# Expert stage of a two-layer kernel: gate and up products transposed, with placed weights as TensorE's stationary operand

## The chip, the cores and the metric

The kernel runs as one program on one core of one Trainium2 chip. The metric is the device time of one execution, in microseconds (us). Engines are named as in the profile: PE is TensorE (PEld its weight loads), DVE is VectorE, ACT is ScalarE, POOL is GpSimd, SP is the sync engine, which here only issues DMAs.

## The reference

Two layers over 8 batches of 512 tokens with 128 features, all in f32. Each layer adds an attention branch and a feed-forward branch to its input; the change touches only the feed-forward branch of the first layer, a top-1 mixture of 8 experts of 352 hidden units:

```
xn = layernorm(x)                                  # 4096 tokens, 128 features
routing = argmax(xn @ router_w.T)                  # one of E = 8 experts per token
for e in range(E):
    xe = where(routing == e, xn, 0)
    g = xe @ gate_w[e].T                           # 128 -> 352
    u = xe @ up_w[e].T                             # 128 -> 352
    y += where(routing == e, (silu(g) * u) @ down_w[e].T, 0)   # 352 -> 128
x = x + attention_0(xn) + y
xn = layernorm(x)
x = x + attention_1(xn) + fp4_feed_forward(xn)     # its three weights are quantised once
```

## The kernel before

Four phases follow each other with a barrier of all engines between them (each is a block of the program): the tokens (normalise, project, route), the attention of layer 0, the experts, and the second layer. In the profile they lie at about 0 to 41, 41 to 448, 448 to 558 and 558 to 829 us.

Routing gives every token a slot in a list sorted by expert (tokens_sorted in DRAM, which is cleared first and filled during attention). Each expert's part of the list is padded to whole blocks of 128 slots, so a block of 128 tokens has one expert; the number of each block's expert lies in the tile EB. 4096 tokens make 32 full blocks; with 8 experts the padding adds some. BLOCKS is 40 here. All experts' weights lie in SBUF in the tile WALL, 1152 columns per expert: gate (384, of which 352 used), up (384) and down (3 x 128).

The expert stage is expert_phase, lines 530 to 747. Its loop over the 40 blocks is written out in rounds of four, and the order on each engine is fixed by hand. For block b:

- SP loads the block's tokens into one of four buffers (load, line 572), four blocks ahead, and stores results (store, line 576).
- PE turns the tokens (turn, line 597: features onto partitions), one block ahead. ACT copies the turned tokens from PSUM to the tile b_XBT (line 656).
- PE makes gate and up (gate_up, line 613): the turned tokens are the stationary operand, the expert's weights are the moving one, 352 columns each, read out of WALL at an address in a register. The result has tokens on partitions.
- ACT makes silu of the gate (line 661), DVE multiplies it with up into b_HX (line 691).
- Down sums over hidden units, so these must lie on partitions. PE turns the hidden block in three pieces (turn_hidden, line 622, into one PSUM bank, HB), and DVE copies them to b_HT (lines 685 and 686).
- PE makes down as three accumulated products (line 631) into one bank, YBK; ACT copies the result to b_YB (line 666).

PE's order for a block b is: turn(b+1), gate_up(b), turn_hidden(b-1), down(b-2). DVE's is: product(b), copy_hidden(b-1). At the head of each round PE's sequencer reads the numbers of the experts of the blocks that it will need into registers (load_experts, line 603): four values in the first round, six in each later one. Semaphores are named for what they count: x_copied, gu_made, silu_done, h_made, h_turned, h_copied, y_made, y_copied.

DVE also quantises the second layer's weights here (quantise_weights, lines 701 to 733): 16 steps, one behind each block from 8 to 23, each waited for.

Of the kernel before, what the change touches and what calls it, by code (L numbers as in the profile page):

```python
# [10 lines left out]
ALU = mybir.AluOpType  # L11
ACT = mybir.ActivationFunctionType
AX = mybir.AxisListType
ds = bass.ds

P = 128
NB, S, D = 8, 512, 128
TOK = NB * S
TPB = S // P
NT = NB * TPB  # L20
# [3 lines left out]
E, I = 8, 352  # L24
IC = 3
IP = IC * P
IR = I - (IC - 1) * P
# [5 lines left out]
RANK = 8  # L33
LORA = 2.0
VW = H * 9
BLOCKS = NT + E
SLOTS = BLOCKS * P
BLK = 16
LN_EPS = 1e-5
# [64 lines left out]
def wait(eng, s, count):  # L104

    if not (isinstance(count, int) and count <= 0):
        eng.wait_ge(s, count)
# [422 lines left out]
def expert_phase(nc, ctx, A, g):  # L530
# [3 lines left out]
    sem, sb = g['sem'], g['sb']  # L534
    XB = sb("b_XB", [P, 4, D])
    XBT = sb("b_XBT", [P, 2, P])
    SG = sb("b_SG", [P, 2, I])
    HX = sb("b_HX", [P, 2, I])
    HT = sb("b_HT", [P, 2, IP])
    YB = sb("b_YB", [P, 4, D])  # L540
    x_in = [sem("b_x_in%d" % k) for k in range(4)]
    y_out = [sem("b_y_out%d" % k) for k in range(4)]
    turned, x_copied, gu_made, silu_done, h_made, h_turned, h_copied, y_made, y_copied = (sem("b_" + n) for n in (
        'turned', 'x_copied', 'gu_made', 'silu_done', 'h_made', 'h_turned', 'h_copied', 'y_made', 'y_copied'))
    TB, GB, UB, HB, YBK = 0, 2, 4, 6, 7
    quant_stepped = sem("b_quant_stepped")
    g.update(fp4_units=ARENA[:, 0:FW])
    ROUNDS = BLOCKS // 4

    def in_rounds(eng, body, begin=None):  # L550

        def one_round(i):
            if begin:
                begin(i)
            for k in range(4):
                body(4 * i + k, k, i)

        for i in range(ROUNDS):
            one_round(i)

    def first_blocks(b, n):
        return isinstance(b, int) and b < n

    def last_blocks(b, n):
        return isinstance(b, int) and b >= BLOCKS - n

    with nc.Block() as block:
        @block.sync
        def _(sp):
            def load(b, lane):  # L570
                wait(sp, turned, b - 3)
                sp.dma_start(XB[:, lane, :], XS[ds(b * P, P), :]).then_inc(x_in[lane], 16)

            def store(b, lane):
                sp.wait_ge(y_copied, b + 1)
                sp.dma_start(YS[ds(b * P, P), :], YB[:, lane, :]).then_inc(y_out[lane], 16)

            def body(b, lane, q):
                if not last_blocks(b, 4):
                    load(b + 4, lane)  # L580
                if not first_blocks(b, 2):
                    store(b - 2, (lane - 2) % 4)

            for k in range(4):
                load(k, k)
            in_rounds(sp, body)
            for b in (BLOCKS - 2, BLOCKS - 1):
                store(b, b % 4)
            for lane in range(4):
                sp.wait_ge(y_out[lane], 16 * ROUNDS)  # L590

        @block.tensor
        def _(pe):
            def turn(b, lane, q):
                pe.wait_ge(x_in[lane], 16 * (q + 1))
                wait(pe, x_copied, b - 1)
                nc.tensor.transpose(PS[:, TB + lane % 2, 0:P], XB[:, lane, :], ident[:, :]).then_inc(turned, 1)

            experts = {}

            def load_experts(i):
                before = 0 if isinstance(i, int) and i == 0 else 2
                _, values = nc.values_load_multi_w_load_instructions(
                    EB[0:1, ds(4 * i - before, 4 + before)], engines=[mybir.EngineType.PE], min_val=0, max_val=E - 1,
                    skip_runtime_bounds_check_because="VectorE clamps a block's expert to the last one")
                experts.update(zip(range(-before, 4), values))

            def gate_up(b, lane):
                e, par = experts[lane], lane % 2
                pe.wait_ge(x_copied, b + 1)  # L610
                wait(pe, h_made, b - 1)
                for bank, k in ((GB, 0), (UB, IP)):
                    mm = nc.tensor.matmul(PS[:, bank + par, 0:I], XBT[:, par, :],  # L613
                                          WALL[:, ds(e, 1), k:k + I].rearrange("p a i -> p (a i)"), start=True, stop=True)
                mm.then_inc(gu_made, 1)

            def turn_hidden(b, par):
                pe.wait_ge(h_made, b + 1)
                wait(pe, h_copied, b)
                for c in range(IC):  # L620
                    w = P if c < IC - 1 else IR
                    tr = nc.tensor.transpose(PS[0:w, HB, c * P:(c + 1) * P], HX[:, par, c * P:c * P + w], ident[:, :])
                tr.then_inc(h_turned, 1)

            def down(b, lane, e):
                pe.wait_ge(h_copied, b + 1)
                wait(pe, y_copied, b)
                for c in range(IC):
                    w = P if c < IC - 1 else IR
                    k = 2 * IP + c * P  # L630
                    mm = nc.tensor.matmul(PS[:, YBK, 0:D], HT[0:w, lane % 2, c * P:(c + 1) * P],  # L631
                                          WALL[0:w, ds(e, 1), k:k + P].rearrange("p a h -> p (a h)"),
                                          start=(c == 0), stop=(c == IC - 1))
                mm.then_inc(y_made, 1)

            def body(b, lane, q):
                if not last_blocks(b, 1):
                    turn(b + 1, (lane + 1) % 4, q if lane < 3 else q + 1)
                gate_up(b, lane)
                if not first_blocks(b, 1):  # L640
                    turn_hidden(b - 1, 1 - lane % 2)
                if not first_blocks(b, 2):
                    down(b - 2, (lane - 2) % 4, experts[lane - 2])

            turn(0, 0, 0)
            in_rounds(pe, body, load_experts)
            turn_hidden(BLOCKS - 1, 1)
            for b in (BLOCKS - 2, BLOCKS - 1):
                down(b, b % 4, experts[b % 4])

        @block.scalar
        def _(act):
            def copy_tokens(b, par):
                act.wait_ge(turned, b + 1)
                wait(act, gu_made, b - 1)
                nc.scalar.copy(XBT[:, par, :], PS[:, TB + par, 0:P]).then_inc(x_copied, 1)

            def silu(b, par):
                act.wait_ge(gu_made, b + 1)
                wait(act, h_made, b - 1)  # L660
                nc.scalar.activation(SG[:, par, :], PS[:, GB + par, 0:I], ACT.Silu).then_inc(silu_done, 1)  # L661

            def copy_result(b, lane, q):
                act.wait_ge(y_made, b + 1)
                wait(act, y_out[lane], 16 * q)
                nc.scalar.copy(YB[:, lane, :], PS[:, YBK, 0:D]).then_inc(y_copied, 1)  # L666

            def body(b, lane, q):
                if not last_blocks(b, 1):
                    copy_tokens(b + 1, 1 - lane % 2)  # L670
                silu(b, lane % 2)
                if not first_blocks(b, 2):
                    copy_result(b - 2, (lane - 2) % 4, q if lane >= 2 else q - 1)

            copy_tokens(0, 0)
            in_rounds(act, body)
            for b in (BLOCKS - 2, BLOCKS - 1):
                copy_result(b, b % 4, ROUNDS - 1)

        @block.vector  # L680
        def _(dve):
            def copy_hidden(b, par):
                dve.wait_ge(h_turned, b + 1)
                wait(dve, y_made, b - 1)
                nc.vector.tensor_copy(HT[:, par, 0:2 * P], PS[:, HB, 0:2 * P])
                nc.vector.tensor_copy(HT[0:IR, par, 2 * P:IP], PS[0:IR, HB, 2 * P:IP]).then_inc(h_copied, 1)

            def body(b, lane, q):
                dve.wait_ge(silu_done, b + 1)
                wait(dve, h_turned, b - 1)  # L690
                nc.vector.tensor_tensor(HX[:, lane % 2, :], PS[:, UB + lane % 2, 0:I], SG[:, lane % 2, :],  # L691
                                        ALU.mult).then_inc(h_made, 1)
                if not first_blocks(b, 1):
                    copy_hidden(b - 1, 1 - lane % 2)

            blocks = lambda x: x.rearrange("p (b f) -> p b f", f=BLK)
            raw, units, mag = blocks(WF[:, 0:FW]), blocks(g['fp4_units']), blocks(ARENA[:, FW:2 * FW])
# [34 lines left out]
                ins.then_inc(quant_stepped, 1)  # L732
                dve.wait_ge(quant_stepped, k + 1)

            def one_round(i, between=None):
                for k in range(4):
                    body(4 * i + k, k, i)
                    if between:
                        between(4 * (i - 2) + k)

            one_round(0)
            one_round(1)
            for i in range(2, 6):
                one_round(i, quantise_weights)
            with dve.Fori(6, ROUNDS) as i:
                one_round(i)
            copy_hidden(BLOCKS - 1, 1)


def attention_phase(nc, ctx, A, g):  # L750
# [942 lines left out]
```

## Time and profile before

| what | value |
|---|---|
| median of 3 runs | 831.54 us (830.42 to 838.32) |
| the profiled execution's own time | 831.02 us |
| its span (first to last instruction) | 829.3 us |
| mean granted TensorE clock | 0.925 |
| PE / DVE / ACT / POOL busy, share of the span | 87% / 77% / 59% / 19% |

The span leaves out what lies around the first and last instruction, 1.7 us. Busy times are unions of instruction records; a matmul's record is longer than the distance to the next one, because matmuls are pipelined, so prices of passes are taken from distances between starts.

### The profile page before, as it was taken

Reading aid. Unit: us, or ns where it says so; the run is one execution under the profiler, and the core shown is the slowest. Engines: PE = TensorE matmul, PEld = TensorE weight load, DVE = VectorE, ACT = ScalarE, POOL = GpSimd, SP = SyncE. Lnnn points to the kernel's source line nnn. Section 1 sums busy time; section 2 is a strip of 40 time slices with the busy share of each in tenths; the row PEclk is TensorE's granted clock in tenths of the full one; section 3 lists DMA queues with packets and bytes.
Section 4 is the critical chain, followed back from the end, with each engine's and each line's share of the span. In section 5 each row is a group of like instructions: output and inputs, shape, how many; then the busy total and the mean of one; then the engine's idle time right before and its main releaser. Section 6 shows DMA issues by size and latency. Waiting matters only on the chain. (4 is left out here: it accounts for less than half of the span.)

```text
span 829.3 us, 14829 instructions
## 1 busy us (share of the span) xinstructions
PE 718.6 (87%) x5292; PEld 384.3 (46%) x5292; DVE 639.3 (77%) x1382; ACT 488.0 (59%) x968; POOL 156.6 (19%) x191
## 2 busy tenths in 40 slices
PE   5879999999999999999997999971897887887795
PEld 3522233232323323233323777760675765775684
DVE  7689998989999998989931456435588789889865
ACT  4705787878887787878884333321454544554551
POOL 5707710000000000000000000006435325324100
PEclk9966999999999999999998999995788989998997
DMA  4652221011111101011010111110000000000000
GB/s 164 195 162 91 82 63 62 2 54 31 54 31 54 32 17 52 17 55 30 2 30 23 45 52 52 51 37 19 10 10 23 14 17 25 14 13 26 2 14 25
DMA packets 39959, 36.37 MB, mean 44 GB/s; under 512 B 5704, under 2 KB 35528, under 8 KB 39888
## 3 DMA queue, kind: packets, MB, share of 16 engines
q1 hardware_dynamic: 31104, 22.56, 8.9%
q10 hardware_dynamic: 6736, 8.67, 3.5%
q0 software_dynamic: 2048, 4.20, 1.7%
q8 instruction: 43, 0.70, 0.3%
q14 instruction: 28, 0.23, 0.1%
HBM read 19.16 MB, written 13.63 MB: 40 GB/s over the span
## 5 line engine op out<-in xcount | busy, mean ns | idle before, releaser
L1008 DVE TENSOR_REDUCE c_MX<-PS 128x1 f32<-128x512 f32 x512 | 320.3, 679 | 25.7 <-PE PS L836 24.3
L981 ACT ACTIVATE PR<-PS 128x512 f32<-128x512 f32 x512 | 283.8, 601 | 82.5 <-PE PS L854 78.8
L836 PE MATMUL PS<-K,ARENA 48*128 48x512 bf16 x512 | 187.6, 401 | 18.3 <-DVE c_MX L1008 12.6
L854 PE MATMUL PS<-ARENA,K 64*128 64x512 bf16 x512 | 180.3, 390 | 0.0
L867 PE MATMUL PS<-PR,VB 128*32 128x256 f32 x2048 | 165.2, 394 | 1.2 <-ACT PR L981 0.5
L1182 POOL DMA_INDIRECT WALL<-results_sorted,d_slots x32 | 36.8, 1150 | 460.3 <-DVE d_slots L1482 451.8
L836 PEld LDWEIGHTS PS<-K,ARENA 48*128 48x128 bf16 x512 | 44.6, 93 | 164.1 <-DVE c_MX L1008 128.7
L867 PEld LDWEIGHTS PS<-PR,VB 128*32 128x32 f32 x2048 | 41.3, 108 | 49.5 <-issue 31.0
L691 DVE TENSOR_TENSOR b_HX<-PS,b_SG 128x352 f32<-128x352 f32 x40 | 21.0, 525 | 55.3 <-ACT b_SG L661 41.3
L613 PE MATMUL PS<-WALL,b_XBT 128*128 x160 | 56.9, 479 | 0.0
L854 PEld LDWEIGHTS PS<-ARENA,K 64*128 64x128 bf16 x512 | 44.1, 93 | 12.2 <-ACT PR L981 6.3
L887 PE MATMUL PS<-ident,c_OS 128*128 128x128 f32 x128 | 41.1, 325 | 3.9 <-DVE c_MT L1024 3.2
L661 ACT ACTIVATE b_SG<-PS 128x352 f32<-128x352 f32 x40 | 18.6, 465 | 37.5 <-PE PS L613 37.5
L1401 ACT COPY WALL<-PS 128x256 f32<-128x256 f32 x32 | 11.9, 372 | 46.4 <-PE PS L1284 46.4
L1284 PE MATMUL PS<-ident,ARENA 128*128 128x128 f32 (+1 forms) x96 | 18.7, 310 | 20.9 <-DVE ARENA L175 20.9
L631 PE MATMUL PS<-WALL,b_HT 128*128 (+1 forms) x240 | 33.4, 275 | 0.5 <-ACT b_YB L666 0.5
L796 POOL DMA_INDIRECT tokens_sorted<-XNORM,SLOT x32 | 31.4, 981 | 10.4 <-issue 9.5
L613 PEld LDWEIGHTS PS<-WALL,b_XBT 128*128 128x128 f32 x160 | 28.3, 197 | 10.6 <-issue 1.5
L887 PEld LDWEIGHTS PS<-ident,c_OS 128*128 128x128 f32 x128 | 17.6, 138 | 32.8 <-issue 31.6
L1299 PE MATMUL PS<-WF,WALL 128*128 128x128 f32 (+1 forms) x192 | 31.2, 306 | 0.7 <-ACT WALL L1402 0.7
L631 PEld LDWEIGHTS PS<-WALL,b_HT 128*128 128x128 f32 (+1 forms) x240 | 29.9, 191 | 0.7 <-issue 0.7
L1314 PE MATMUL PS<-TURNS,SW 128*128 128x512 f32 x32 | 27.3, 1006 | 2.8 <-ACT TURNS L1416 2.8
(227 smaller groups left out, 1121.9 us busy)
## 6 DMA issues: line engine op xcount, KB each, us to landing
WALL<-in_experts ACTq DMA_DIRECT2D x8, 576.0 KB, 3.7
qk_parts<-TURNS SPq DMA_DIRECT2D x8, 512.0 KB, 3.3
ARENA<-qk_parts SPq DMA_DIRECT2D x96, 32.0 KB
K<-qk_parts SPq DMA_DIRECT2D x48, 64.0 KB
tokens_sorted<-zeros ACTq DMA_DIRECT2D x1, 2560.0 KB, 11.8
b_XB<-tokens_sorted SPq DMA_DIRECT2D x40, 64.0 KB, 1.8
results_sorted<-b_YB SPq DMA_DIRECT2D x40, 64.0 KB, 1.5
VB<-V SPq DMA_DIRECT2D x8, 288.0 KB
```

What stands on the lines that cost most here:

```text
L613: mm = nc.tensor.matmul(PS[:, bank + par, 0:I], XBT[:, par, :], WALL[:, ds(e, 1), k:k + I].rearrange("p a i -> p (a i)"), start=True, stop ...
L631: mm = nc.tensor.matmul(PS[:, YBK, 0:D], HT[0:w, lane % 2, c * P:(c + 1) * P], WALL[0:w, ds(e, 1), k:k + P].rearrange("p a h -> p (a h)"), ...
L796: pool.indirect_dma_start(out=XS[:, :], out_offset=bass.IndirectOffsetOnAxis(ap=SLOT[:, t:t + 1], axis=0), in_=XNORM[:, t, :], in_offset=None,
L836: nc.tensor.matmul(PS[:, k % TURNS, :], Q2[strip, par, r, j % PAIR, t * P:(t + 1) * P], K2[strip, par, r, :], start=True, stop=True).then_ ...
L854: nc.tensor.matmul(PS[:, SCB + k % TURNS, :], K2[strip, par, r, t * P:(t + 1) * P], Q2[strip, par, r, HEAD[i] % PAIR, :], start=True, stop ...
L867: mm = nc.tensor.matmul(PS[32 * j:32 * j + 32, OB, q], VB[:, par, k:k + 32], PR[:, u % 2, j, q], start=(t == 0 and half == 0), stop=(t == ...
L887: tr = nc.tensor.transpose(PS[:, MB, t * P:(t + 1) * P], OS[:, t * P:(t + 1) * P], ident[:, :])
L981: nc.scalar.activation(PR[:, u % 2, HEAD[j], :], PS[:, SCB + k % TURNS, :], ACT.Exp, scale=float(HD) ** -0.5).then_inc(exp_done, 1)
L1008: nc.vector.tensor_reduce(MX[:, r % 2, j, t:t + 1], PS[:, k % TURNS, :], AX.X, ALU.max, negate=True).then_inc(mx_read, 1)
L1182: pool.indirect_dma_start(out=YG[:, t, :], out_offset=None, in_=YS[:, :], in_offset=bass.IndirectOffsetOnAxis(ap=slots[:, t:t + 1], axis=0 ...
L1299: mm = nc.tensor.matmul(y, HT[0:w, t % 2, c * P:(c + 1) * P], WF[0:w, (2 * IC + c) * P:(2 * IC + c + 1) * P], start=False, stop=(c == IC - 1))
L1314: nc.tensor.matmul(PS[:, 2 + k, :], WT[4 + k], XT[:, 0, :], start=True, stop=True).then_inc(projected, 1)
```

## The change

BLOCKS becomes 39 (32 full blocks, and at most one more for each expert but one). Gate and up are computed with hidden units on partitions: the stationary operand is now a 128 x 128 piece of the weights, the moving one the 128 turned tokens, three pieces each for gate and up (384 columns, padding included). The product silu(gate) x up then already has the layout that down wants, so turn_hidden, its PSUM bank and copy_hidden go away, and DVE's product writes b_HT itself. The gate and up weights of a block's expert are first copied by DVE out of WALL, at an address in a register, into one half of a new tile WGU inside ARENA (place_weights, two blocks ahead), and PE reads them there at a fixed address. Gate and up have a semaphore each. The result has two PSUM banks instead of one, and down follows its block by one block instead of two. Each engine's loop is written out over all 39 blocks; the register reads stay at every fourth block, of five values on PE, and DVE has one of its own, of four values. The quantisation steps stay behind blocks 8 to 23.

The diff, cut to its core (what it removes of PE, ACT and DVE code is in the functions above):

```
@@ -33,7 +33,7 @@
 RANK = 8
 LORA = 2.0
 VW = H * 9
-BLOCKS = NT + E
+BLOCKS = NT + E - 1
 SLOTS = BLOCKS * P
 BLK = 16
...
-    SG = sb("b_SG", [P, 2, I])
-    HX = sb("b_HX", [P, 2, I])
+    SG = sb("b_SG", [P, 2, IP])
     HT = sb("b_HT", [P, 2, IP])
+    taken = 2 * FW + 3 * FW // BLK
+    WGU = ARENA[:, taken:taken + 4 * IP].rearrange("p (b i) -> p b i", b=2)
     YB = sb("b_YB", [P, 4, D])
...
+    turned, x_copied, w_placed, gate_made, up_made, silu_done, h_made, y_made, y_copied = (sem("b_" + n) for n in (
+        'turned', 'x_copied', 'w_placed', 'gate_made', 'up_made', 'silu_done', 'h_made', 'y_made', 'y_copied'))
+    TB, GB, UB, YBK = 0, 2, 4, 6
...
+    def block_experts(engine, first, end):
+
+        names = range(max(first, 0), min(end, BLOCKS))
+        _, values = nc.values_load_multi_w_load_instructions(
+            EB[0:1, ds(names.start, len(names))], engines=[engine], min_val=0, max_val=E - 1,
+            skip_runtime_bounds_check_because="VectorE clamps a block's expert to the last one")
+        return dict(zip(names, values))
...
+            for b in range(4):
+                load(b)
+            for b in range(BLOCKS):
+                if b + 4 < BLOCKS:
+                    load(b + 4)
+                if b >= 1:
+                    store(b - 1)
+            store(BLOCKS - 1)
...
+            def hidden(b, bank, k, done):
+                for c in range(IC):
+                    mm = nc.tensor.matmul(PS[:, bank + b % 2, c * P:(c + 1) * P], WGU[:, b % 2, k + c * P:k + (c + 1) * P],
+                                          XBT[:, b % 2, :], start=True, stop=True)
+                mm.then_inc(done, 1)
...
+                wait(pe, y_copied, b - 1)
...
+                    mm = nc.tensor.matmul(PS[:, YBK + b % 2, 0:D], HT[0:w, b % 2, c * P:(c + 1) * P],
+                                          WALL[0:w, ds(experts[b], 1), k:k + P].rearrange("p a h -> p (a h)"),
...
+            experts = {}
+            turn(0)
+            for b in range(BLOCKS):
+                if b % 4 == 0:
+                    experts.update(block_experts(mybir.EngineType.PE, b - 1, b + 4))
+                if b + 1 < BLOCKS:
+                    turn(b + 1)
+                pe.wait_ge(x_copied, b + 1)
+                pe.wait_ge(w_placed, b + 1)
+                wait(pe, h_made, b - 1)
+                hidden(b, GB, 0, gate_made)
+                hidden(b, UB, IP, up_made)
+                if b >= 1:
+                    down(b - 1)
+            down(BLOCKS - 1)
...
+                act.wait_ge(gate_made, b + 1)
...
+                nc.scalar.activation(SG[:, b % 2, :], PS[:, GB + b % 2, 0:IP], ACT.Silu).then_inc(silu_done, 1)
...
+            copy_tokens(0)
+            for b in range(BLOCKS):
+                if b + 1 < BLOCKS:
+                    copy_tokens(b + 1)
+                silu(b)
+                if b >= 1:
+                    copy_result(b - 1)
+            copy_result(BLOCKS - 1)
...
+            def place_weights(b):
+                wait(dve, up_made, b - 1)
+                nc.vector.tensor_copy(WGU[:, b % 2, :], WALL[:, ds(experts[b], 1), 0:2 * IP].rearrange(
+                    "p a i -> p (a i)")).then_inc(w_placed, 1)
...
+            def hidden(b):
+                dve.wait_ge(silu_done, b + 1)
+                dve.wait_ge(up_made, b + 1)
+                nc.vector.tensor_tensor(HT[:, b % 2, :], PS[:, UB + b % 2, 0:IP], SG[:, b % 2, :], ALU.mult).then_inc(h_made, 1)
...
+            STEPS, FIRST_STEP = 16, 8
+            experts = block_experts(mybir.EngineType.DVE, 0, 2)
+            place_weights(0)
+            place_weights(1)
+            for b in range(BLOCKS):
+                if b % 4 == 0:
+                    experts = block_experts(mybir.EngineType.DVE, b + 2, b + 6)
+                hidden(b)
+                if b + 2 < BLOCKS:
+                    place_weights(b + 2)
+                if FIRST_STEP <= b < FIRST_STEP + STEPS:
+                    quantise_weights(b - FIRST_STEP)
```

## Rows read from the trace of the kernel before

**Rows 1.** The page, parts 1, 2, 5: busy; clock by slice; a group (mean ns).

```profile
PE 718.6 (87%) x5292; PEld 384.3 (46%) x5292; DVE 639.3 (77%) x1382; ACT 488.0 (59%) x968; POOL 156.6 (19%) x191
...
PEclk9966999999999999999998999995788989998997
...
L631 PEld LDWEIGHTS PS<-WALL,b_HT 128*128 128x128 f32 (+1 forms) x240 | 29.9, 191 | 0.7 <-issue 0.7
```

**Rows 2.** Busy time by stretch: us, busy (instructions) by engine, PEclk, DMA share, GB/s.

```profile
500.00:510.00 10.00, 9.35 (x57) 7.28 (x56) 6.58 (x16) 3.67 (x12) 0.00 (x0) 1.00 0.20 55
```

**Rows 3.** Timeline of one block: start us, us, engine, line, instructions [idle before, releaser].

```profile
507.10 0.27 PE L597 MATMUL PS<-ident,b_XB 128*128 128x128 f32 x1
...
507.21 1.35 PE L613 MATMUL PS<-WALL,b_XBT 128*128 x4
507.29 0.41 DVE L685 COPY b_HT<-PS 128x256 f32<-128x256 f32 x1
...
507.62 0.28 DVE L686 COPY b_HT<-PS 96x128 f32<-96x128 f32 x1
...
508.39 0.49 PE L622 MATMUL PS<-ident,b_HX 128*128 128x128 f32 x3
...
508.59 0.46 ACT L661 ACTIVATE b_SG<-PS 128x352 f32<-128x352 f32 x1 [0.86 <-PE PS L613]
508.72 0.83 PE L631 MATMUL PS<-WALL,b_HT 128*128 x6
509.14 0.53 DVE L691 TENSOR_TENSOR b_HX<-PS,b_SG 128x352 f32<-128x352 f32 x1 [0.60 <-DVE ARENA L728]
...
509.39 0.27 PE L597 MATMUL PS<-ident,b_XB 128*128 128x128 f32 x1
```

**Rows 4.** The stage's start: timeline, and the row of a stretch.

```profile
448.17 6.06 SPq L572 DMA_DIRECT2D b_XB<-tokens_sorted  x7
...
450.96 2.71 PE L613 MATMUL PS<-WALL,b_XBT 128*128 x4
...
458.68 1.35 PE L613 MATMUL PS<-WALL,b_XBT 128*128 x4
...
450.00:453.00 3.00, 2.86 (x6) 1.67 (x7) 0.00 (x0) 1.81 (x3) 0.00 (x0) 0.50 0.32 89
```

**Rows 5.** Timeline of the stage's end.

```profile
550.23 1.35 PE L613 MATMUL PS<-WALL,b_XBT 128*128 x4
...
552.89 0.28 DVE L686 COPY b_HT<-PS 96x128 f32<-96x128 f32 x1
553.28 0.30 PEld L622 LDWEIGHTS PS<-ident,b_HX 128*128 128x128 f32 x3 [0.89 <-DVE b_HX L691]
...
555.05 0.93 PE L631 MATMUL PS<-WALL,b_HT 128*128 x6 [0.55 <-ACT b_YB L666]
556.01 0.27 ACT L666 COPY b_YB<-PS 128x128 f32<-128x128 f32 x1 [1.21 <-PE PS L631]
...
558.34 0.17 DVE L1482 COPY d_slots<-SLOT 128x4 uint32<-128x4 uint32 x1 [3.85 <-PEq L567]
```

**Rows 6.** Register reads (ns least/median/most, first and last start); timeline at a round's head.

```profile
L603 PEldq TENSOR_LOAD <-EB x1: 527/527/527, 450.0 to 450.0; - x1
...
L603 PEldq TENSOR_LOAD <-EB x1: 1465/1465/1465, 510.9 to 510.9; - x1
...
509.92 0.28 DVE L686 COPY b_HT<-PS 96x128 f32<-96x128 f32 x1
...
511.01 0.83 PE L631 MATMUL PS<-WALL,b_HT 128*128 x6
...
512.51 0.30 PE L597 MATMUL PS<-ident,b_XB 128*128 128x128 f32 x1 [0.66 <-issue]
```

**Rows 7.** VectorE's groups by shape: busy us, mean ns of one | idle before.

```profile
L728 DVE TENSOR_TENSOR ARENA<-ARENA 128x560 f32<-128x560 f32 x2 | 1.5, 726 | 0.0
...
L722 DVE TENSOR_SCALAR ARENA<-ARENA 128x560 f32<-128x560 f32 x2 | 0.9, 438 | 0.0
```

## Prediction: what the change does to the time

> **What bounds the kernel now.** I read the page first. It puts TensorE at 87% of the span, and its row of granted clock has 9, at or near the full 2.4 GHz, in the slices from 456 to 560 us (the 23rd to the 27th of 40, 20.7 us each), which are the stretch that this change rewrites [rows 1]. The chain that ended last on the page says little of this stretch, so I went by stretches of time. From 500 to 510 us TensorE is busy 9.35 of 10 us, VectorE 6.58 even with weight quantisation on it, ScalarE 3.67, GpSimd nothing [rows 2]. So in the expert stage TensorE sets the pace and everything else has room.
>
> The timeline of one block shows how [rows 3]. A block starts with the turn of the next tokens at 507.10, gate and up start at 507.21, the three turns of the hidden units at 508.39, down at 508.72, and the next block's turn at 509.39: a period of 2.29 us with no gap on TensorE. From these starts each kind of pass has its price. An f32 product is two passes (gate and up are two products, "x4"). A pass with 352 moving columns takes (508.39 - 507.21)/4 = 0.295 us; a turn is one pass of 128 columns, 0.11 us; down is six passes of 128 columns, 0.67 us, so 0.112 us each. The check: 0.11 + 4 x 0.295 + 3 x 0.11 + 6 x 0.112 = 2.29.
>
> Four blocks don't take 4 x 2.29, though. The gate of block 3 starts at 458.68 [rows 4] and that of block 39 at 550.23 [rows 5]: 36 blocks in 91.55 us. 36 x 2.29 is 82.4, less 0.11 for the turn that block 39 has not; 9.2 us are left over for nine rounds, 1.02 us each. It is the register read of the experts' numbers by TensorE's sequencer: 1.465 us for six values, begun at 510.9, while the last down had started at 511.01 and would have been followed at 511.68; the next turn comes at 512.51 [rows 6]. The read began 0.7 us after VectorE's copy of the previous hidden block ended (509.92 + 0.28 = 510.20). That copy is what the sequencer had waited for (the turn of hidden units may not overwrite its bank earlier); the 0.7 us is the dispatch of the turns and of down behind it. So the read starts late because a VectorE result comes late in the block, and 0.8 us of it shows.
>
> **Part 1: the passes of a block.** Gate and up become six products with 128 tokens as moving columns: 12 passes of 128 columns. Their geometry (an own 128 x 128 f32 weight load for each pass) is exactly down's, so they cost down's 0.112 each: 1.34 us against 1.18 before. This part alone loses 0.16 us, because 384 columns are computed for 352 and each pass has its 5 ns of overhead. The three turns of hidden units go: minus 0.33. The new block is 19 x 0.112 = 2.12 us, 0.17 less.
>
> What of the weight loads? A load of down takes 0.191 us by its record [rows 1], its six passes start 0.112 apart [rows 3], and each pass has a load of its own: so a load overlaps the pass before. The Trainium skill, "TensorE: Matmul & The Clock Gate", Part 3, "The mechanism", says against this change that LDWEIGHTS overlaps with in-flight MATMULs "only when row_grp differs". The new loads all use the full 128 rows, so by that rule each would stand in front of its pass, as in the slower rival below; down in this trace does not obey it.
>
> **Part 2: one block less.** 39 in place of 40; with every block after the third at its new price, the steady stretch is 35 periods instead of 36. Together with part 1: 36 x 2.29 - 35 x 2.12 = 82.4 - 74.2 = 8.2 us saved, and 0.16 lost in the last block's own gate and up.
>
> **Part 3: the register read.** TensorE now reads five values. The first read of the trace, four values, took 0.527 us and a read of six 1.465 [rows 6]; five lie between, 1.0 by the line, and I keep both ends. What matters more is when it starts. After the change the sequencer waits, ahead of down(b-1), for the product of block b-1 alone. Let E be the end of that block's up passes. Silu starts after the gate passes (E - 0.67), 0.20 later as now (508.39 to 508.59), and takes 0.49 for 384 columns (0.46 for 352); so it ends about E, and VectorE's product starts at E + 0.20 when the up bank is seen. It takes 0.56 (0.53 and 32 columns more at 1 ns each, the difference between the copies of 256 and 128 columns): ready at E + 0.76. With 0.7 of dispatch at the most (no turns in it any more), the read starts by E + 1.5 and ends at E + 2.0 to 2.9. TensorE has work until E + 0.67 (down of the block before) + 0.11 + 1.34 + 0.67 = E + 2.79. So between nothing and 0.25 us shows; I take 0.1 for each of nine rounds in place of 1.02: 8.3 us saved. It needs the sequencer to be ahead of the engine when it comes to that wait; it has 2.12 us for a body, and the whole dispatch of turns, regops and down took 0.7 now.
>
> **Part 4: VectorE.** It drops two copies (0.41 + 0.28) and gains one of 768 elements, SBUF to SBUF, from an address in a register, and a register read of four values each four blocks. No row has this copy. The nearest one-source operation from SBUF to SBUF in f32 took 438 ns for 560 elements, a two-source one 726 [rows 7]; if the first moves two elements in the time in which the second moves one, an element costs 1.03 ns and an instruction 0.15 us besides. So the copy costs 0.55 or 0.94 us; I take 0.55, since it has one source like the first. Instructions follow each other some 0.08 closer than their length (507.29 to 507.62 for 256 columns). A block then needs 0.47 + 0.47 = 0.94 us of 2.12, and in the 16 blocks with a quantisation step 0.94 + 0.73 = 1.7, plus a read of 0.5 to 1.5 each fourth: 1.8 to 2.05. Under TensorE's 2.12. The copy for block b+2 ends at E(b) + 1.3 and is needed at E(b) + 2.8. ScalarE: 0.27 + 0.49 + 0.27 in 2.12. Nothing of this reaches the end; if the cover is gone it is the third rival.
>
> **Part 5: start and end.** At the start TensorE waits for tokens: the first load is issued at 448.17 and gate starts at 450.96 [rows 4]. VectorE can read two registers (under 0.6 us) and place two blocks (1.1 us) by 450. The clock is at 1.2 GHz there (0.50 granted) until about 455; 12 passes of 128 columns at 0.213 are 2.56 us, against four of 352, 2.35. Worked through at that clock, the gate of block 3 starts at 458.7 as before: nothing. At the end, before: up ends at 550.23 + 1.18 = 551.41; then turns that wait on VectorE (552.89 + 0.28, seen at 553.28), down of 38, the single result bank, down of 39 at 555.05, its copy at 556.01 and the second layer's first instruction at 558.34 [rows 5]: 6.93 us. After: product ready at E + 0.76, down from E + 0.87 to E + 1.55, copy at E + 1.8 to 2.1, then the same 2.06 us of store and barrier (558.34 - 556.28): 4.15. Saved 2.8.
>
> **The sum.** 8.2 - 0.16 + 8.3 + 0 + 2.8 = 19.1 us. The profiled execution took 831.02 (span 829.3), so 811.9; the median of the three runs is 831.54, 0.5 above it. I give 812.
>
> **The rivals.** (a) The register read stays exposed: TensorE's sequencer has more to dispatch (10 products instead of 6 products and 4 turns, one wait more), and if it has no lead the round costs 1.02 as now: 812 + 8.3 = 820. For it: it has never been seen with a lead of over 0.8 us here. Against: it began the read of 510.9 a full 0.8 us before the engine ran out. (b) The twelve new loads are not hidden, the slower side: if a pass can't start until its load's record is over, 0.19 us, each of 12 x 39 passes costs 0.08 more: 812 + 37 = 849. It decides from 19.1/468 = 41 ns more per pass. For it: no row has twelve such loads in a row, nor loads out of a tile whose other half VectorE is writing. Against: down's six passes at 0.112. (c) VectorE binds in the 16 quantising blocks: with the copy at 0.94 a block needs 0.47 + 0.87 + 0.76 + up to 0.37 = 2.1 to 2.5, up to 0.33 over TensorE's, 16 times, less the 1.2 us of slack at the start: 812 to 816. (d) Behind the stage the granted clock falls to 5 and 7 tenths in two slices [rows 1]; where the second layer meets the lower level may move with its earlier start, an estimated 1 or 2 us either way.
>
> **How the numbers follow.** Forecast, 809 to 815: 0.62. (a) 817 to 821: 0.16. (c) alone beyond 815: 0.08. (b): 0.04. Something of (d) or less than the sum at both ends, 805 to 809 or 821 to 831: 0.10. The range that leaves out 2 in 10 is 807 to 820. One per cent, 8 us, is about what a measurement of this kernel can tell from no change: faster by more is all but (b) and part of the last, 0.93; within it 0.03; slower 0.04.
>
> **What would show it.** In the profile after: twelve gate and up passes 0.112 apart; a block every 2.12 us; turns at the head of a round late by under 0.3 us (part 3; 0.8 or more is rival (a)); VectorE's placing copy 0.55 us long and nothing waiting for it; about 4.2 us from the last up pass to the second layer's first instruction; the stage over near 539 us instead of 558. I am wrong if TensorE waits inside a block: for the placed weights (c) or with loads of its own in the way (b).

## The result, and the profile after

The changed kernel took 811.32 us (median of 4 runs, 810.45 to 814.14) against 833.11 us before (4 runs, 830.42 to 838.32): ratio 0.976, 95% interval 0.972 to 0.980. The forecast was 812 in a range of 807 to 820.

The profiled execution has a span of 812.4 us (before 829.3). The page's busy row and clock row after, beside [rows 1], and its group of the new weight loads (us busy, mean ns of one):

```profile
PE 706.0 (87%) x5473; PEld 395.3 (49%) x5473; DVE 637.4 (78%) x1340; ACT 487.1 (60%) x965; POOL 156.3 (19%) x191
...
PEclk9976999999999999999999999986698988998996
...
L589 PEld LDWEIGHTS PS<-b_XBT,ARENA 128*128 128x128 f32 x468 | 56.8, 196 | 0.1
```

The share of TensorE's busy time didn't change, though TensorE is busy for 12.6 us less and makes 181 passes more: the share says nothing of this change. Busy time by stretch does (columns as in [rows 2], two rows of the stage):

```profile
480.00:490.00 10.00, 10.00 (x91) 9.96 (x90) 7.09 (x15) 4.21 (x15) 0.00 (x0) 1.00 0.21 60
...
510.00:520.00 10.00, 10.00 (x92) 10.00 (x91) 5.12 (x10) 4.15 (x15) 0.00 (x0) 1.00 0.22 61
```

TensorE has 91 passes in 10 us and no idle time, where it had 57 in 10 us, some of them longer, and 0.65 us idle. One block in the timeline, the answer to [rows 3] (L585 is the turn, L589 gate and up, L599 down, L657 the product, L650 the placing copy, L630 silu, L635 and L625 the copies of result and tokens):

```profile
508.39 0.27 PE L585 MATMUL PS<-ident,b_XB 128*128 128x128 f32 x1
508.40 1.42 PEld L589 LDWEIGHTS PS<-b_XBT,ARENA 128*128 128x128 f32 x12
508.45 0.55 DVE L650 COPY ARENA<-WALL 128x768 f32 x1
508.51 1.50 PE L589 MATMUL PS<-b_XBT,ARENA 128*128 128x128 f32 x12
...
509.38 0.49 ACT L630 ACTIVATE b_SG<-PS 128x384 f32<-128x384 f32 x1 [0.35 <-PE PS L589]
...
509.84 0.83 PE L599 MATMUL PS<-WALL,b_HT 128*128 x6
510.10 0.56 DVE L657 TENSOR_TENSOR b_HT<-PS,b_SG 128x384 f32<-128x384 f32 x1 [1.09 <-PE PS L589]
...
510.51 0.28 PE L585 MATMUL PS<-ident,b_XB 128*128 128x128 f32 x1
```

508.39 to 510.51 is a period of 2.12 us. Gate and up take 509.84 - 508.51 = 1.33 us for twelve passes, 0.111 each, with twelve weight loads that lie under them. A load's record is 0.19 to 0.20 us long (the mean of all 468, those at the lower clock included, is 196 ns), which is more than the distance between two passes.

A round's head, the answer to [rows 6]: the read of five values, VectorE's product and copy of the block before, and TensorE (ends and starts as there; L553 is the read).

```profile
L553 PEldq TENSOR_LOAD <-EB x1: 1247/1247/1247, 468.0 to 468.0; - x1
```

```profile
466.80 0.83 PE L599 MATMUL PS<-WALL,b_HT 128*128 x6
467.47 0.27 PE L585 MATMUL PS<-ident,b_XB 128*128 128x128 f32 x1
467.58 1.50 PE L589 MATMUL PS<-b_XBT,ARENA 128*128 128x128 f32 x12
468.92 0.83 PE L599 MATMUL PS<-WALL,b_HT 128*128 x6
469.59 0.27 PE L585 MATMUL PS<-ident,b_XB 128*128 128x128 f32 x1
```

```profile
467.05 0.56 DVE L657 TENSOR_TENSOR b_HT<-PS,b_SG 128x384 f32<-128x384 f32 x1 [1.09 <-PE PS L589]
```

With E = 466.80 as the end of the up passes, the product is ready at E + 0.81, the read starts at E + 1.2 and ends at about E + 2.5, and the next turn starts at E + 2.79, where it would start without a read. The read starts 0.43 us behind the end of the product here, and 0.41 to 0.51 us behind it in all nine rounds. A rest shows at five of the nine heads, those of blocks 12, 16, 20, 24 and 32: the turn is about 0.05 us late and the gate and up passes behind it take 0.09 longer (0.17 at block 24), 0.76 us in all. The first four follow quantisation steps, the last does not.

The stage's start and end, beside [rows 4, 5]; L563 is the first load of tokens, L1444 the second layer's first instruction.

```profile
449.14 3.34 SPq L563 DMA_DIRECT2D b_XB<-tokens_sorted  x6
450.08 1.03 DVE L650 COPY ARENA<-WALL 128x768 f32 x2 [1.24 <-PEq L752]
451.10 0.14 PEld L585 LDWEIGHTS PS<-ident,b_XB 128*128 128x128 f32 x1 [3.18 <-DMA b_XB<-tokens_sorted]
...
459.10 1.17 PE L589 MATMUL PS<-b_XBT,ARENA 128*128 128x128 f32 x9
...
533.98 1.50 PE L589 MATMUL PS<-b_XBT,ARENA 128*128 128x128 f32 x12
...
535.58 0.56 DVE L657 TENSOR_TENSOR b_HT<-PS,b_SG 128x384 f32<-128x384 f32 x1 [1.45 <-PE PS L589]
...
537.25 0.27 ACT L635 COPY b_YB<-PS 128x128 f32<-128x128 f32 x1 [0.80 <-PE PS L599]
...
539.67 0.17 DVE L1444 COPY d_slots<-SLOT 128x4 uint32<-128x4 uint32 x1 [3.54 <-PEq L558]
```

From these rows and [rows 4, 5] the stage falls into pieces, first load to second layer:

| piece | before | after | saved |
|---|---|---|---|
| first load to the gate of block 3 | 10.51 | 9.96 | 0.55 |
| gate of block 3 to gate of the last block | 91.55 | 74.88 | 16.67 |
| the last block's own gate and up | 1.18 | 1.34 | -0.16 |
| from there to the second layer | 6.93 | 4.35 | 2.58 |
| the stage | 110.17 | 90.53 | 19.64 |

The span fell by only 16.9: ahead of the stage the profiled execution took 0.97 us more (449.14 against 448.17), behind it 1.8 more (812.4 - 539.67 = 272.7 against 271.0). Whether these 2.8 us belong to the change was the first question for the chip.

### The profile page after: what moved, and what is told of

The parts are those of the page before. It is cut to its first block and busy times, and to the rows that moved or that the text cites. A ratio compares the mean times of both kernels' runs of the same rounds, so it can differ in the third digit from the quotient of the medians.

```text
span 812.4 us, 15017 instructions
## 1 busy us (share of the span) xinstructions
PE 706.0 (87%) x5473; PEld 395.3 (49%) x5473; DVE 637.4 (78%) x1340; ACT 487.1 (60%) x965; POOL 156.3 (19%) x191
## 5 line engine op out<-in xcount | busy, mean ns | idle before, releaser
L589 PE MATMUL PS<-b_XBT,ARENA 128*128 128x128 f32 x468 | 60.3, 280 | 0.0
L589 PEld LDWEIGHTS PS<-b_XBT,ARENA 128*128 128x128 f32 x468 | 56.8, 196 | 0.1
L657 DVE TENSOR_TENSOR b_HT<-PS,b_SG 128x384 f32<-128x384 f32 x39 | 21.7, 558 | 37.4 <-PE PS L589 34.5
L1246 PE MATMUL PS<-ident,ARENA 128*128 128x128 f32 (+1 forms) x96 | 19.1, 316 | 20.7 <-DVE ARENA L175 20.7
L758 POOL DMA_INDIRECT tokens_sorted<-XNORM,SLOT x32 | 31.4, 980 | 10.4 <-issue 9.4
L599 PE MATMUL PS<-WALL,b_HT 128*128 (+1 forms) x234 | 32.6, 275 | 0.1
L635 ACT COPY b_YB<-PS 128x128 f32<-128x128 f32 x39 | 10.4, 266 | 33.1 <-PE PS L599 33.1
L599 PEld LDWEIGHTS PS<-WALL,b_HT 128*128 128x128 f32 (+1 forms) x234 | 29.2, 192 | 0.3 <-issue 0.3
```

What stands on the lines that cost most here:

```text
L589: mm = nc.tensor.matmul(PS[:, bank + b % 2, c * P:(c + 1) * P], WGU[:, b % 2, k + c * P:k + (c + 1) * P], XBT[:, b % 2, :], start=True, st ...
L599: mm = nc.tensor.matmul(PS[:, YBK + b % 2, 0:D], HT[0:w, b % 2, c * P:(c + 1) * P], WALL[0:w, ds(experts[b], 1), k:k + P].rearrange("p a h ...
L1246: tr = nc.tensor.transpose(PS[0:w, 7, c * P:(c + 1) * P], HQ[:, t * I + c * P:t * I + c * P + w], ident[:, :])
```

## The experiments

The theory: TensorE sets the pace of the stage, so its time is passes times price plus what shows of the register reads, and nearly half of the gain is that the reads start early enough to be covered. Rivals: the reads are cheap anyway; a wait or dispatch is the floor of a block; VectorE is near its limit; the rest of the span became dearer. Each experiment starts from the changed kernel unless said otherwise. The stage (first load of tokens to the second layer's first instruction), worked out in each trace and cut at the turn of block 4 and at the last turn:

| kernel | to the turn of block 4 | to the last turn | to the second layer | stage | ratio to before |
|---|---|---|---|---|---|
| before | 10.39 | 89.37 | 10.40 | 110.17 | |
| changed | 9.85 | 72.87 | 7.81 | 90.53 | 0.976 |
| changed, again | 9.91 | 72.86 | 7.81 | 90.58 | 0.979 |
| 40 blocks | 10.92 | 74.98 | 7.73 | 93.63 | 0.979 |
| read late | 9.86 | 81.19 | 7.80 | 98.85 | 0.987 |
| silu late | 10.46 | 76.63 | 8.27 | 95.36 | 0.985 |
| before, read early | 9.84 | 81.08 | 10.40 | 101.31 | 0.992 |
| copy twice | 10.53 | 74.93 | 7.81 | 93.27 | 0.978 |
| read earlier still | 9.58 | 72.11 | 7.81 | 89.50 | 0.976 |
| the same, 8 turns ahead | 9.61 | 72.11 | 7.81 | 89.53 | 0.975 |
| three turns more | 11.90 | 83.26 | 7.80 | 102.96 | 0.993 |

The ratio is to the kernel before as it was measured beside each group of runs on the same chip. The first column moves by 1 us and more with the clock of the first blocks (second experiment), so effects are read in the second and third.

**The changed kernel again.** No edit.

> The changed kernel once more. The stage (from the first load of tokens to the second layer's first VectorE instruction) lasted 90.5 us in its first trace and 110.2 before; the rest of the span was 721.9 us against 719.1, though nothing in the rest was changed but a smaller clear. Theory: the stage is fixed at 90.5 within 0.5 us, and the rest varies from execution to execution by 2 or 3 us. Rival: the rest is really 2.8 us dearer after the change (TensorE's clock in the second layer), and comes out near 722 again.

Measured: 813.75 us (4 runs), ratio 0.979 (0.975 to 0.983); stage 90.58 us. Behind it 271.4 us this time. Over the nine other traces of this study but that of the last experiment, the part ahead of the stage was 447.8 to 449.7 us and the part behind 269.5 to 273.4, and before's 448.2 and 270.9 lie inside both. So the stage repeats within 0.1 us and the rest varies by 2 to 4 us with nothing changed in it; the 2.8 us need not belong to the change. That none of them does is not shown: there is one trace of the kernel before, its rest of 719.1 us is near the lower end of the others (717.9 to 722.3, mean 721.0), and a part of up to 2 us would not stand out. The kernel before with nothing but its read moved, further below, has 721.1 too.

**One block more.**

```
-BLOCKS = NT + E - 1
+BLOCKS = NT + E
```

> The changed kernel with 40 blocks instead of 39. Theory: one block more is one period, 2.12 us, on a TensorE without gaps: stage 92.6 us, total 2.1 above the changed kernel. Rival: the dropped block was worth its share of the round too, as before, 2.5 us, or nothing, if the end of the stage is set by stores.

Measured: 813.71 us, ratio 0.979 (0.975 to 0.983); the steady part 74.98 us, 2.11 more: one period. The stage grew by 3.1, for another 1 us lies at the start, where TensorE had the lower clock for longer. Rows of the same stretch, the changed kernel's first and this one's second:

```profile
454.00:458.00 4.00, 4.00 (x34) 4.00 (x33) 2.05 (x4) 1.58 (x6) 0.00 (x0) 0.88 0.00 0
```

```profile
454.00:458.00 4.00, 4.00 (x23) 4.00 (x22) 1.12 (x3) 1.25 (x3) 0.00 (x0) 0.55 0.00 0
```

34 passes against 23 at a granted clock of 0.88 against 0.55. The first load of tokens was issued at nearly the same time in both (449.14 and 449.50). In the total one block can't be told from nothing.

**The register read made late.**

```
                 if b % 4 == 0:
+                    wait(pe, up_made, b)
                     experts.update(block_experts(mybir.EngineType.PE, b - 1, b + 4))
```

> The changed kernel, but TensorE's sequencer waits, ahead of each register read after the first, for the up passes of the block before. Theory (the largest term of the gain, 8 to 9 us, is that the read now starts early enough to lie under passes): the read of 1.26 us then starts about 0.1 after those passes end, the engine has 0.67 us of down left, and 0.13 pass from the read to the next turn: 0.8 us appear in each of nine rounds, total 7 to 8 us above the changed kernel, TensorE idle at each round's head. Rival: the reads were cheap anyway since the sequencer catches up, and the gain came from passes: under 2 us.

Measured: 821.51 us, ratio 0.987 (0.983 to 0.992); the steady part 81.19 us, 8.3 more, and nothing elsewhere. A round's head (TensorE, and the read):

```profile
L553 PEldq TENSOR_LOAD <-EB x1: 1239/1239/1239, 470.1 to 470.1; - x1
```

```profile
469.87 0.83 PE L599 MATMUL PS<-WALL,b_HT 128*128 x6
471.48 0.30 PE L585 MATMUL PS<-ident,b_XB 128*128 128x128 f32 x1 [0.78 <-issue]
471.62 1.57 PE L589 MATMUL PS<-b_XBT,ARENA 128*128 128x128 f32 x12
```

The read starts 0.2 after the up passes end at 469.87, and the turn comes at 471.48 instead of 470.54: 0.94 us late, and the passes behind it lose another 0.09, so a round costs 1.03, which is the 1.02 of the kernel before. The added wait stands just ahead of the read, and what follows it, the read (1.24 us) and the step from it to the turn (0.17), accounts for the whole delay. The rival is out.

**Silu behind the up passes.**

```
-                act.wait_ge(gate_made, b + 1)
+                act.wait_ge(up_made, b + 1)
```

> The changed kernel, but silu waits for the up passes as before the change instead of the gate passes. Theory: the product comes 0.5 us later (ready at 1.3 instead of 0.76 us after the up passes), and with it the register read, which had a lead of 0.2 us in the trace: 0.3 to 0.4 us appear in each of nine rounds, and 0.5 once at the end: 3 to 4 us above the changed kernel. Rival: down has over a microsecond of slack against the product, so nothing moves but the end: 0.5 us.

Measured: 816.66 us, ratio 0.985 (0.980 to 0.990); the steady part 76.63 us, 3.8 more, and 0.46 at the end. A round's head:

```profile
L553 PEldq TENSOR_LOAD <-EB x1: 1371/1371/1371, 487.1 to 487.1; - x1
```

```profile
485.30 0.83 PE L599 MATMUL PS<-WALL,b_HT 128*128 x6
485.97 0.27 PE L585 MATMUL PS<-ident,b_XB 128*128 128x128 f32 x1
486.08 1.50 PE L589 MATMUL PS<-b_XBT,ARENA 128*128 128x128 f32 x12
487.42 0.83 PE L599 MATMUL PS<-WALL,b_HT 128*128 x6
488.60 0.30 PE L585 MATMUL PS<-ident,b_XB 128*128 128x128 f32 x1 [0.35 <-issue]
```

The read starts at E + 1.8 (E = 485.30) instead of E + 1.2 and, at 1.37 us, takes a little longer too; the turn is 0.51 us late, and as much in five of the nine rounds; in the others 0.1 to 0.4. Here too the read starts 0.43 us behind the product's end (0.43 to 0.56 in the nine rounds): the product moved, and the read with it. The mechanism holds: down itself had its slack (487.42 is on time), but the read queued behind it in the sequencer had not. So the semaphore of its own for gate is worth about 4 us here, through an instruction that uses neither gate nor silu.

**The kernel before with its read moved, and nothing else.**

```
                 gate_up(b, lane)
+                if lane == 3 and q + 1 < ROUNDS:
+                    load_experts(q + 1, following)
                 if not first_blocks(b, 1):
                     turn_hidden(b - 1, 1 - lane % 2)
...
+                if lane == 3 and q + 1 < ROUNDS:
+                    experts.update(following)
```

(and the first round's read ahead of the loop).

> The kernel before, with nothing of the change but the place of the register read: the sequencer reads the next round's experts behind gate and up of a round's last block, ahead of its wait for the turns of hidden units, instead of at the head of the next round. Theory (the round cost 1.02 us only because the sequencer came to the read late): the read lies under the gate and up passes; rounds cost 0.1 to 0.3 us, the stage falls from 110.2 to 102 or 103, the total by 7 to 8.5 us, nearly half of the whole change's gain, with all turns and copies still there. Rival: the read only moves its delay to the turns behind it, and the stage stays above 108.

Measured: 824.81 us against 831.47 of the kernel before on the same chip, ratio 0.992 (0.989 to 0.995); the steady part 81.08 us instead of 89.37, 8.3 less (the stage 8.9, with 0.55 of clock at its start). (L597 turn, L615 gate and up, L624 turns of hidden units.)

```profile
L605 PEldq TENSOR_LOAD <-EB x1: 1469/1469/1469, 504.6 to 504.6; - x1
```

```profile
504.88 0.28 PE L597 MATMUL PS<-ident,b_XB 128*128 128x128 f32 x1
505.00 1.35 PE L615 MATMUL PS<-WALL,b_XBT 128*128 x4
506.24 0.52 PE L624 MATMUL PS<-ident,b_HX 128*128 128x128 f32 x3
506.60 0.83 PE L633 MATMUL PS<-WALL,b_HT 128*128 x6
507.27 0.27 PE L597 MATMUL PS<-ident,b_XB 128*128 128x128 f32 x1
```

The read of six values lies from 504.6 to 506.1 under turn, gate and up. The turns of hidden units start 1.24 us behind the gate instead of 1.18, and the round is 0.1 us longer than four periods of 2.29. The first of the nine loses 0.35, the others between nothing and 0.12. So 8.3 us, about as much as the reads gave in the change (8.4), can be had by this alone, with every turn and copy still in place. In the total the interval is 0.5 to 1.1% of 831, which is 4.6 to 9.1 us.

**The placing copy made twice.**

```
+                nc.vector.tensor_copy(WG2[:, b % 2, :], WALL[:, ds(experts[b], 1), 0:2 * IP].rearrange(
+                    "p a i -> p (a i)"))
                 nc.vector.tensor_copy(WGU[:, b % 2, :], WALL[:, ds(experts[b], 1), 0:2 * IP].rearrange(
```

(WG2 is an unused tile of the same size in ARENA.)

> The changed kernel with each placing copy made twice by VectorE (the first into an unused tile), which gives the placing 1.0 us instead of 0.5, as the dearer of the two prices in the prediction would. Theory: outside the quantising blocks VectorE needs 1.4 us of 2.12, nothing changes; in them 0.47 + 0.95 + 0.76 + 0.24 for its own register read = 2.4, so it binds and pushes the product, and with it TensorE's read, late: stage 92 to 95 us, all of it between blocks 8 and 24. Rival: VectorE's slack covers it, 90.5 us as before.

Measured: 813.89 us, ratio 0.978 (0.976 to 0.981); the steady part 74.93 us, 2.1 more. VectorE in two quantising blocks (L660 product, L651 and L653 the copies, L694 a quantisation step):

```profile
501.69 0.56 DVE L660 TENSOR_TENSOR b_HT<-PS,b_SG 128x384 f32<-128x384 f32 x1
502.16 0.55 DVE L651 COPY ARENA<-WALL 128x768 f32 x1
502.63 0.56 DVE L653 COPY ARENA<-WALL 128x768 f32 x1
503.10 0.73 DVE L694 TENSOR_TENSOR ARENA<-ARENA 128x560 f32<-128x560 f32 x1
503.87 0.56 DVE L660 TENSOR_TENSOR b_HT<-PS,b_SG 128x384 f32<-128x384 f32 x1
```

VectorE has no gap and a period of 2.18 us, just over TensorE's 2.12. By the starts in these rows a quantising block of the changed kernel needs 0.47 for the product, 0.47 for one copy and 0.77 for the step, so it has 0.4 us of slack on VectorE, and a second copy uses it up. Most of the loss is not in the blocks themselves, though. It comes through the register read: the product falls behind block by block, the read starts 0.43 us behind it, and the periods at the heads of blocks 12, 16 and 24 grow to 2.41, 2.63 and 3.06 us. Where VectorE had caught up the period is 2.12. The rival is out; the stage, 93.3, is within what I expected, but 0.7 of it lies in the first column.

**The read placed earlier still, and with TensorE kept busy ahead of the stage.** The first puts the read of the next round behind the up passes of each fourth block, the second has this too and adds eight turns of the identity ahead of the first tokens (in both the read at the head of a round goes, and its values are taken over behind down):

```
                 hidden(b, UB, IP, up_made)
+                if b % 4 == 3:
+                    following = block_experts(mybir.EngineType.PE, b, b + 5)
                 if b >= 1:
                     down(b - 1)
...
             experts = {}
+            for _ in range(8):
+                nc.tensor.transpose(PS[:, YBK + 1, 0:P], ident[:, :], ident[:, :])
```

> The changed kernel with TensorE's register read for the next round placed behind the up passes of a round's last block, ahead of the wait for the product, instead of at the head of the next round. Theory: only the 0.05 to 0.15 us per round that the trace still shows can go: stage 89.5 to 90.2 us instead of 90.5, not measurable in the total. Rival: other waits take its place, 90.5 or more.

> As e6, with eight turns of the identity by TensorE (results unused) while it waits for the stage's first tokens. At its start the stage runs its first passes at the lower granted clock: the first three blocks take 1 to 2.5 us longer than 2.12 each, and by 1 us more in one trace than in another. Theory: with the engine busy ahead of the tokens, the higher level comes earlier in the stage: stage 88 to 89 us. Rival: the level in the first microseconds doesn't depend on these few passes, and nothing changes.

Measured: 812.61 us, ratio 0.976 (0.973 to 0.979); with the eight turns 812.01 us, ratio 0.975 (0.972 to 0.978). In both the steady part is 72.11 us, 34 periods of 2.12: the last 0.76 us of the reads is gone. That is the shortest stage of the study, and the total can't tell it from the changed kernel. The eight turns, from 449.2 to 450.3 us, gained nothing: the first column is 9.61 with them and 9.58 without, and TensorE still had a granted 0.50 from 452 to 454 us.

```profile
452.00:454.00 2.00, 2.00 (x11) 2.00 (x11) 0.00 (x0) 1.87 (x3) 0.00 (x0) 0.50 0.24 67
```

**Three turns more in each block.**

```
             def turn(b):
...
+                for c in range(1, 4):
+                    nc.tensor.transpose(PS[:, TB + b % 2, c * P:(c + 1) * P], ident[:, :], ident[:, :])
                 nc.tensor.transpose(PS[:, TB + b % 2, 0:P], XB[:, b % 4, :], ident[:, :]).then_inc(turned, 1)
```

> The changed kernel with three turns of the identity added ahead of each turn of tokens (results unused): the three passes of 128 columns that the change took out of a block are put back, without their waits. Theory: the stage is the number of its passes and nothing else, so 39 x 3 x 0.11 = 12.9 us come on top, less 1 us of register reads that the longer blocks cover; stage 102 to 103.5 us, blocks of 2.45. Rival: a block has a floor from waits or from dispatch (44 instruction records instead of 38), and more than 0.33 us per block appears, or less, if 2.12 is itself such a floor.

Measured: the steady part 83.26 us, 34 periods of 2.45 and 10.4 more than 72.87; the stage 102.96 us, 12.4 more; every period from there on is 2.45 us (470.55 to 473.00, L586 being the three, L587 the turn of tokens):

```profile
470.55 0.49 PE L586 MATMUL PS<-ident 128*128 128x128 f32 x3
470.88 0.27 PE L587 MATMUL PS<-ident,b_XB 128*128 128x128 f32 x1
470.99 1.50 PE L591 MATMUL PS<-b_XBT,ARENA 128*128 128x128 f32 x12
472.33 0.83 PE L601 MATMUL PS<-WALL,b_HT 128*128 x6
473.00 0.49 PE L586 MATMUL PS<-ident 128*128 128x128 f32 x3
```

So a block is its passes, and 2.12 is no floor of another kind. The total was 828.76 us (10 runs, 821.55 to 832.15), ratio 0.993 (0.989 to 0.997): 3 to 5 us more above the changed kernel (811.3 and 813.8) than the stage explains. They are behind the stage, which took 278.3 us in its trace against 269.5 to 273.4 in all others, at the same instructions: TensorE is busy for 213 us there instead of 208, VectorE for 206 in both. Rows of that part, by the changed kernel and by this one:

```profile
540.00:812.00 272.00, 207.92 (x1232) 165.30 (x1230) 206.16 (x454) 121.75 (x244) 93.10 (x95) 0.84 0.06 16
```

```profile
552.00:830.00 278.00, 213.46 (x1233) 170.52 (x1233) 206.41 (x455) 121.72 (x244) 93.34 (x95) 0.83 0.06 16
```

It is not this kernel's alone. On the same chip the kernel before ran 13 times: seven executions took 828.4 to 831.2 us at a mean granted clock of 0.925 to 0.932, six took 834.3 to 838.6 at 0.917 to 0.921. Of the ten of this kernel, eight took 826.7 to 832.2 us at 0.917 to 0.923, and the two at 0.930 and 0.931 took 824.1 and 821.6. These two are 8 to 13 us above the changed kernel, and the stage explains 12.4. What makes an execution lose clock in the second layer wasn't tested; it stays open.

## Why the prediction came true, and where it missed, point by point

- **Part 1, passes.** 2.12 us per block, forecast and measured; gate and up 1.33 for 1.34. The three turns put back give their 0.33 again. Rival (b), weight loads that aren't hidden, is out: twelve loads of 0.19 us under passes 0.111 apart, all with the full 128 rows. The Trainium skill, "TensorE: Matmul & The Clock Gate", Part 3, "The mechanism", says that LDWEIGHTS overlaps with in-flight matmuls "only when row_grp differs"; at rival (b)'s price that would have made about 849. This stream decides against that sentence; the same section also names loads into a background weight buffer as pulled ahead, and that would fit these rows.
- **Part 2, one block less.** Priced at one period; the period at the end of the 40-block trace is 2.12. Right, but not to be seen in the total.
- **Part 3, the register read.** Steady stretch: 74.88 measured for 75.1 forecast, so 0.7 us of nine reads still show instead of 9.2; not 0.1 in each round, but 0.14 to 0.21 in five and nothing in four. Product ready at E + 0.81 for E + 0.76, read from E + 1.2 for "by E + 1.5". The length of the read was mis-sized: it takes 1.25 to 1.35 us and not the 1.0 read off a line between 0.527 for four values and 1.465 for six, for four values took 1.00 at the stage's end. The sum did not hang on it: it took 0.1 per round out of a span of 0 to 0.25, in which the upper end stood too. The read's start is the largest single term, and the four experiments that moved it (later by 1.1 us, later by 0.5, earlier in either kernel) moved the steady part by +8.3, +3.8, -8.3 and -0.8 us. Rival (a) is out, though only by 0.3 us of lead. (In it the prediction counts 6 products and 4 turns per block before; by the kernel it is 5 and 4, against 9 and 1 after, which add up to its 10. Nothing rests on it.)
- **Part 4, VectorE.** The copy took 0.55 us, the cheaper price, also from an address in a register. Rival (c) is out for this kernel and begins 0.4 us per block further on; where it begins, it costs through the register read and not only through VectorE's own period, which the prediction's price for it left out.
- **Part 5, start and end.** The end gave 2.6 us for 2.8; of it only the share of the earlier silu was tested apart (0.46 us), not those of the turns that are gone and of the second result bank. At the start the forecast was nothing and 0.55 us came. This step missed: it took the clock to be what it was before, but the granted clock was back at 1.00 some 5.9 us after the first load of tokens (455.0 us) instead of 7.1 (455.3). The kernel before with its read moved shows the same 0.55, and the other traces vary by 1 us and more, so this is a draw and no gain.
- **The sum.** Stage 19.6 us saved for 19.1. The other phases took 2.8 us more in that one pair of traces; the prediction had them unchanged, with 1 or 2 us either way in rival (d), and over the traces they vary by 4 us with nothing changed. That the total of 812 came within 1 us is partly luck: the changed kernel's other median is 813.75, and its distance to the kernel before was 21.8 us the first time and 18.3 the second. What is confirmed within 1 us is the stage, not the total.

## What to carry to other kernels

In this kernel a register read cost by when it started: look for what its engine's sequencer has to wait for just ahead of it, and move either the wait's producer earlier or the instruction ahead of the wait, before changing any arithmetic. A 1.5 us register read was worth 1 us per round or about 0.1 by that alone. Where an engine is full, price the stretch by its passes, taken from distances between starts; and compare stages between fixed instructions of two traces, since the rest of this 800 us kernel moved by 2 to 4 us by itself, and once by more.

## What the runs showed of the hardware

- A register read (TENSOR_LOAD out of the tile EB) by TensorE's sequencer takes 0.53 us for four values at the stage's start and 1.00 at its end, 1.23 to 1.37 for five, 1.46 to 1.58 for six; VectorE's took 0.31 for one, 0.96 to 1.11 for four. With enough passes queued it cost the engine nothing: the kernel with the read earlier still has 34 periods of 2.12 us, reads included.
- The second layer, with the same instructions, took 269.5 to 273.4 us in ten traces, and 278.3 in the one of the kernel with three turns more; TensorE's busy time in it went with it (205.8 us in 269, 213.5 in 278), VectorE's did not (205.7 and 206.4).
- Eight passes of TensorE ahead of the tokens, from 449.2 to 450.3 us and at a granted clock of 1.00, didn't spare it the lower clock from 452 on.
